# How the engine programs close, and the order of the last nine groups of down matmuls

### What does this kernel compute?

```python
C = int(np.ceil(T * K / E * CAP_FACTOR))            # 640 slots per expert
buf = jnp.zeros((E, C, d), x_flat.dtype).at[e_flat, safe_pos].set(x_flat[tok], mode='drop')
gate_up = jnp.einsum('ecd,edm->ecm', buf, w_up_gate)
gate, up = jnp.split(gate_up, [I], axis=-1)         # I = 352
h = jax.nn.silu(gate) * up
out_buf = jnp.einsum('eci,eid->ecd', h, w_down)
gathered = out_buf[e_flat, jnp.minimum(safe_pos, C - 1)]
gathered = gathered * valid[:, None].astype(x_flat.dtype)
y = jnp.zeros((T, d), x_flat.dtype).at[tok].add(w[:, None] * gathered)
```

### What was edited?

The block that holds the five engine programs is opened with `no_gpsimd_drain=True`. The wait for all scattered rows is taken from the end of GpSimd's program and put at the end of SyncE's. TensorE's last nine groups are put in another order: the third chunk of tile 2 comes before the first two chunks of tile 4.

```diff
-        block = ctx.enter_context(nc.Block())
+        block = ctx.enter_context(nc.Block(no_gpsimd_drain=True))
...
             with sp.Fori(1, E) as e:
                 for c in range(NC):
                     load_expert(e, c)
+            sp.wait_ge(s_put, 16 * SLOTS)
...
             pool_expert(E - 1, False, False, True)
             for t in range(HALF[1][0], CT):
                 store_out(E - 1, t)
-            pool.wait_ge(s_put, 16 * SLOTS)
...
             pe_expert(E - 1, False, True)
 
-            for t in range(HALF[1][0], CT):
+            def early_down(t):
                 after(pe, s_y3, (E - 1) * CT + t - 3)
                 down_part(E - 1, t, range(NC - 1))
-            for t in range(HALF[1][0], CT):
+
+            def late_down(t):
                 down_part(E - 1, t, range(NC - 1, NC)).then_inc(s_d3, 1)
+
+            early_down(2)
+            early_down(3)
+            late_down(2)
+            early_down(4)
+            late_down(3)
+            late_down(4)
```

### What did one profiled run look like?

The page is one execution under the profiler, slowest core; times in us unless marked ns, Lnnn a source line. Parts: engine busy times, 40 slices in busy tenths (PEclk is TensorE's granted clock), DMA queues, the critical chain, the costliest instruction groups (busy, mean ns, idle before and its releaser), DMA issues. The chain is left out here.

```text
span 819.6 us, 13334 instructions
## 1 busy us (share of the span) xinstructions
PE 790.5 (96%) x4108; PEld 676.7 (83%) x4109; DVE 481.0 (59%) x884; ACT 229.2 (28%) x422; POOL 237.1 (29%) x309
## 2 busy tenths in 40 slices
PE   7899999989999999999999999999999999999993
PEld 6688888866888888888888888898989999999992
DVE  7788887654446696654545545755455454554521
ACT  4222223312122321212221213333334333343310
POOL 2555542200071000200000000655345553454241
PEclk9999999999999999999999999999999999999997
DMA  8332543180110101301011011467464474544321
GB/s 287 112 110 99 184 141 117 57 283 0 39 41 7 38 1 39 103 1 38 0 38 38 0 38 40 149 221 238 154 194 130 158 226 141 191 145 158 119 80 49
DMA packets 66736, 86.21 MB, mean 105 GB/s; under 512 B 17198, under 2 KB 44846, under 8 KB 66704
## 3 DMA queue, kind: packets, MB, share of 16 engines
q0 software_dynamic: 15696, 47.24, 17.2%
q1 hardware_dynamic: 51008, 38.58, 15.7%
HBM read 64.68 MB, written 24.79 MB: 109 GB/s over the span
## 5 line engine op out<-in xcount | busy, mean ns | idle before, releaser
L1229 PE MATMUL ps<-area_b,area_a 128*128 128x512 f32 x1032 | 241.9, 390 | 0.0
L1229 PEld LDWEIGHTS ps<-area_b,area_a 128*128 128x128 f32 x1032 | 193.3, 188 | 40.3
L1354 PE MATMUL ps<-area_a 128*128 (+5 forms) x1152 | 179.5, 311 | 0.0
L1354 PEld LDWEIGHTS ps<-area_a 128*128 128x128 f32 (+1 forms) x1152 | 167.4, 180 | 3.5
L1264 PE MATMUL ps<-area_a 128*128 128x512 f32 x528 | 128.9, 393 | 0.0
L899 DVE TENSOR_TENSOR acc<-acc,ps 128x512 f32<-128x512 f32 x176 | 115.0, 682 | 9.0 <-DMA acc<-xh_rows 6.9
L1264 PEld LDWEIGHTS ps<-area_a 128*128 128x128 f32 x528 | 99.7, 190 | 21.0 <-DVE area_a L705 0.4
L1166 PE MATMUL ps<-area_a,area_b 128*128 x456 | 114.5, 400 | 1.0 <-ACT area_b L539 1.0
L910 DVE TENSOR_TENSOR gated<-gated,ps 128x512 f32<-128x512 f32 x44 | 30.2, 687 | 122.8 <-PE ps L1229 122.7
L1166 PEld LDWEIGHTS ps<-area_a,area_b 128*128 128x128 f32 x456 | 82.9, 188 | 17.9 <-issue 1.2
L1367 PE MATMUL ps<-area_b 128*128 (+2 forms) x360 | 90.0, 395 | 0.0
(11 more groups left out here) (161 smaller groups left out, 683.4 us busy)
## 6 DMA issues: line engine op xcount, KB each, us to landing
raw_u<-in_L_ffn_w_up_gate SPq DMA_DIRECT2D x32, 256.0 KB, 3.2
raw_u<-n_L_ffn_shared_w_up_gate SPq DMA_DIRECT2D x22, 256.0 KB, 3.2
acc<-in_ctx SPq DMA_DIRECT2D x4, 1024.0 KB, 8.7
acc<-xh_rows SPq DMA_DIRECT2D x4, 1024.0 KB, 10.9
raw_d<-in_L_ffn_w_down SPq DMA_DIRECT2D x16, 256.0 KB, 4.7
acc<-xh_rows SPq DMA_DIRECT2D x12, 256.0 KB, 3.8
raw_d<-in_L_ffn_shared_w_down SPq DMA_DIRECT2D x11, 256.0 KB, 3.7
raw_u<-in_L_ffn_w_up_gate SPq DMA_DIRECT2D x14, 192.0 KB, 3.9
```

Of the source, the lines that this page charges most:

```text
L1229: mm = pe.matmul(ps[:, g, :], weights[:, g, w, k, :], h2_t[:, b, m, k, :], start=(i == 0), stop=(i == 3 * KD - 1))
L1354: mm = pe.matmul(ps[0:m, g, 0:n], up_w[:, c, g, w, k, 0:m], g_t[:, e % 2, a, k, t0 * P:t1 * P], start=(i == 0), stop=(i == 3 * KD - 1))
```

### How fast was the old version?

| What | Value |
|---|---|
| Time, median of 3 runs (lowest to highest) | 820.81 us (817.11 to 823.22) |
| Profiled execution: its own time | 821.36 us |
| Profiled execution: its span | 819.6 us |
| Granted TensorE clock, mean | 0.991 |
| TensorE matmuls, busy | 790.5 us (96%) |
| VectorE, busy | 481.0 us (59%) |
| ScalarE, busy | 229.2 us (28%) |
| GpSimd, busy | 237.1 us (29%) |

### Did it help?

The kernel now needs 1.1% less time.

| | before | after |
|---|---|---|
| Time, median of 4 runs each (lowest to highest) | 820.38 us (817.11 to 823.22) | 812.09 us (809.33 to 812.72) |
| Ratio, 95% interval | | 0.9894 (0.985 to 0.9937) |
| Profiled execution: time / span | 821.36 / 819.6 us | 812.08 / 810.3 us |
| TensorE matmuls, busy | 790.5 us | 791.0 us |
| Start of the last 27 matmuls | 798.93 us | 799.21 us |

The kernel became faster by 1.06%, about 8.3 us by the medians. The work of the engines is unchanged (TensorE 791.0 us against 790.5, GpSimd 237.7 against 237.1), and the time outside the span too: 1.8 us in both executions.

A forecast was written before the change was run, and what follows sets the result against it. No throughput bound where the change acts: a closing chain from TensorE's last down matmuls over VectorE's add to GpSimd's three stores, then idle time. 820.8 - 0.6 (order) - 6.5 (drain) = 813.7 us, range 810.5 to 819.5.

The forecast's parts named there:

- new order of TensorE's last matmuls: Closing stretch: tile 2 handed over after 15 matmuls instead of 21, 1.41 us earlier; last store starts 0.6 us sooner.
- about two thirds, 6.5 us, for the drain: After the last store: GpSimd's drain takes 6.5 us of the 9.6 us idle after 810 us, and its removal saves that.
- silence: Stretch after the last store with every engine idle, 9.6 us from 810 us to the span's end at 819.6.
- common closing of the engines: End of the span: the part of the 9.6 us idle time that is not GpSimd's drain and stays after the change.
- all but a microsecond of the silence is drain: Idle end of the span: GpSimd's drain fills all of it but a microsecond, giving about 811.5 us.
- the chance for faster by over 1%: Whole kernel: probability 0.36 of a gain over 1%, against 0.62 within 1% and 0.02 slower by over 1%.
- the moved wait: Kernel's end: SyncE's wait for the last rows only replaces GpSimd's, with no saving of its own counted.
- The strongest way to the other side: Kernel's end: idle time is fixed program closing, draining an empty queue is free, SyncE's wake-up eats 0.6 us; 821 us.

### Why was the prediction right, and where a term was off?

The prediction said 813.7 us, with 810.5 to 819.5 as its range; the time was 812.09 us. It named two terms: a saving of 0.6 us from the new order of TensorE's last matmuls, and a saving of 6.5 us from the missing drain, 7.1 us together. The direction and both mechanisms were right. That the number came within 1.6 us is in part luck: inside the profiled executions the two terms are worth 0.57 and about 9.06 us, 9.63 together, while the medians of four runs each moved by 8.3 us, with runs of one kernel 3 to 6 us apart.

**The main cause: GpSimd's drain stood at the end of the kernel, in series, for 9 us.** Before, 10.59 us passed between the end of the last store's instruction (809.01 us) and the end of the span (819.6 us), with no engine counted as busy. With only the drain taken away, by the option `no_gpsimd_drain=True`, and neither the wait nor the order changed, it was 1.53 us, and the kernel took 812.04 us, as good as the full change with its 812.09. The 10.59 us come apart like this: 1.28 us until the last rows have landed and GpSimd goes on (with only the wait moved to SyncE the stretch shrank to 9.31 us), about 9.06 us of drain, and 0.25 us of common closing (what followed the last add when GpSimd's program ended 20 us early and its drain was hidden behind TensorE).

**The step that was mis-sized: "about two thirds, 6.5 us, for the drain".** The prediction counted 9.6 us of silence from 810 us on, itself said that no row splits it, and left 3 of them to a common closing of the engines that would stay. The common closing is 0.25 us, and the drain's price is 9.06 us. What is left behind the last store is mostly the landing of the last rows, which ends at 810.3 us before and 810.0 after; the prediction's own other case ("all but a microsecond of the silence is drain", 811.5 us) was the one that came. The undersized term also pulled down the chance for faster by over 1%, to 0.36; the ratio is 0.9894, but its interval (0.985 to 0.9937) has 1% inside it, so this outcome alone does not judge the chance.

**Right: the order of the matmuls.** The prediction counted 6 matmuls of 0.235 us, 1.41 us, by which tile 2 comes sooner, and saw that this doesn't reach the end: tile 3 still comes after the 24th of them, and two stores 1.27 us apart must follow it. Measured from the start of the last 27 matmuls, the first store came 1.36 us sooner and the last one ended 0.57 us sooner, in the full change and with the order changed alone. The last chunk of tile 2 did not stall TensorE either: its 27 matmuls took 6.36 us against 6.34. In the time of a whole run the 0.57 us can't be seen: the full change and the drain alone differ by 0.05 us, and runs of one kernel differ by over 3 us.

**Right: the moved wait is neutral here.** The prediction took it that SyncE's wait merely replaces GpSimd's. Without the drain, 1.58 us follow the last store with SyncE waiting and 1.53 with GpSimd waiting. Where the drain stays, the move paid 1.28 us in the trace, since the drain then runs while the last rows land; in the times that was a ratio of 0.9979 (0.9954 to 1.0004), which can't be told from no change.

**The strongest way to the other side** was that the silence is a fixed closing and the drain of an empty queue costs nothing. The first half is refuted by the 0.25 us. The second is, too: the kernel before had waited for all its rows when its drain began, and the drain still took 9 us.

Two statements of the Trainium skill bear on this. Its page "Runtime: NRT & Kernel Launch", section "The ~15µs preamble/postamble breakdown", lists about 1.5 us for a barrier of all engines behind the kernel, then resets of semaphores and transfer rings. Read as the cause of the silence this would have spoken for the fixed closing. The traces speak against that reading: the 9 us went with the drain alone, 0.25 us of common closing lie inside the span, and 1.8 us between span and device time are there in both kernels. Which of the page's stages lie in which of these, no run shows. Its page "DMA: Bandwidth & Descriptors", section "Anatomy of one DMA — SWDGE (gpsimd) path", puts about 2.0 us of fixed cost on a transfer issued from GpSimd. The same section of the Trainium skill has most of it as completion, not setup. The traces agree on the sum: from the start of the last store's instruction 0.98 + 1.28 = 2.26 us pass until its rows have landed, though its tile of mostly empty slots moved nearly nothing (1 GB/s from 809 to 810 us). They do not agree on the split: in the kernel before, the instruction begins at 808.03, its packets move only from 809.5 to 809.8, and about 0.5 us follow until 810.3, so the larger part lies ahead of the first packet. The landing stayed whichever engine waited for it.

### What carries over to other kernels?

Compare the end of the last busy instruction with the end of the span: the chain of waits stops at the former, and here 10.6 us lay behind it, 9 of them the drain that a block puts behind GpSimd's program by default. Where a semaphore wait already guarantees that every transfer has landed, close without it; where the drain must stay, it is hidden behind the other engines if GpSimd's program ends early enough. Measured is 20 us ahead, which hid it whole; that some 10 us would do is an estimate from its 9.06 us. Only having another engine wait for the last transfers started the drain 1.28 us sooner. An order that releases the first of three queued stores 1.4 us sooner is worth only what is left after the later ones' own inputs, here 0.57 us.

### What did the runs show of the hardware?

- The drain cost about 9.06 us, whether the last rows had just landed (before) or were still under way when it began (the wait moved alone): it added no wait of its own for them. It counts as busy time of no engine and appears in no group, wait or chain of these profiles. So the runs show what the option takes away, 9 us behind GpSimd's program; what GpSimd does in them, beyond the option's name, they do not show.
- Closing all five engine programs together took 0.25 us from VectorE's last add to the end of the span, where GpSimd had ended long before.
- The packets of a store, taking the bursts of packets in the order of the stores, began to move about 1.5 us after its instruction began: in the kernel before, stores at 805.48, 806.76 and 808.03 us, packets from 807.0, 808.2 and 809.5; in the kernel after, stores at 804.40, 806.47 and 807.75, packets from 805.9, 808.0 and 809.2.
- The same 27 last matmuls began at 798.93, 799.21, 799.08, 796.52 and 796.87 us in the five profiled executions of kernels with the same work ahead of them. This spread of 2.7 us, which no edit explains, is why single times are of no use for terms below a microsecond, while distances inside one trace (10.08, 10.09, 10.07 us with the old order; 9.51 and 9.51 with the new) repeat to 0.02 us. A part of it has a place: with only the order changed, TensorE began the long row of shared-MLP matmuls at 156.0 us and its last one at 525.9, against 155.7 and 528.0 before, and the granted clock from 170 to 180 us was 1.00 there, all of it at the upper level of 2.4 GHz, and 0.84 before, a part of it at the lower level of 1.2 GHz (TensorE busy for 6.7 and 6.0 of these 10 us). Why, and where the rest arises, stays open.
